# The tail of a cross-attention and mixture-of-experts kernel: another bank for the last outputs, one reduction moved ahead, and the expert mixing dealt out differently

## The edit

Five things, all behind slot 31:

- the outputs of pair 31 go to `sc_bank[0]` (bank 1), and so wait for the exponentials and no more for ScalarE's copy; `norm0` and `down/0` go to bank 6, `out_proj/0` to bank 1;
- VectorE's first reduction for the batch before, `reduce_half(0, 0)`, stands ahead of the reciprocals;
- VectorE mixes the eight experts of tile 1 of the batch before (`mix_before`), ahead of the gates of the last batch; ScalarE no more weighs them and GpSimd no more sums them, but adds VectorE's two rows;
- of the last batch, ScalarE weighs experts 6 and 7 of tile 0 and 4 to 7 of tile 1 (`weigh`), GpSimd sums these, and VectorE mixes six and four (`MIXED`); one addition more follows for each tile;
- `moe3` of the last batch is computed before `moe2`.

```diff
 TAIL_STEPS = [
-    ("norm0", LAST, 1), ("norm1", LAST, 2), ("norm2", LAST, 4), ("norm3", LAST, 5),
-    ("out_proj/0", LAST, 6), ("out_proj/1", LAST, 7),
-    ("h_T/0", LAST, 0), ("down/0", LAST, 1), ("query/0", LAST, 2), ("keyval2/0", LAST, 4),
+    ("norm0", LAST, 6), ("norm1", LAST, 2), ("norm2", LAST, 4), ("norm3", LAST, 5),
+    ("out_proj/0", LAST, 1), ("out_proj/1", LAST, 7),
+    ("h_T/0", LAST, 0), ("down/0", LAST, 6), ("query/0", LAST, 2), ("keyval2/0", LAST, 4),
...
-    ("gate/1", LAST, 4), ("moe2", LAST, 7), ("moe3", LAST, 5),
+    ("gate/1", LAST, 4), ("moe3", LAST, 5), ("moe2", LAST, 7),
 ]
+MIXED = [6, 4]
...
+        def outputs_bank(j):
+            return sc_bank[0] if j == NPAIR - 1 else pv_bank
...
             def times_values(j):
-                if j:
+                if j == NPAIR - 1:
+                    pe.wait_ge(s_exp, 2 * NPAIR)
+                elif j:
                     pe.wait_ge(s_u, j)
...
+            def weigh(t, experts):
+                act.wait_ge(s_y, TT * (LAST - 1) + 1)
+                act.wait_ge(t_gate, t + 1)
+                act.wait_ge(*made(f"moe{2 * t + 1}", LAST))
+                side = side_banks[SIDE[f"moe{2 * t + 1}", LAST][0]]
+                for i in experts:
+                    nc.scalar.activation(moe[:, t, i, :], side[:, D * (i - 4):D * (i - 4) + D], ACT.Copy,
+                                         scale=gate_last[:, t, i:i + 1]).then_inc(t_weigh, 1)
...
             take("moe0", before)
             take("moe1", before)
-            take("moe2", before)
...
             take("h2_T/1", LAST)
-            take("moe3", before)
+            weigh(0, (6, 7))
             gate_exps_tile(1)
+            weigh(1, (4, 5, 6, 7))
...
+                    if i == 4:
+                        dve.wait_ge(t_weigh, 2)
...
+            def mix_before():
+                b = LAST - 1
+                dve.wait_ge(s_gate, TT * (b + 1))
+                dve.wait_ge(*taken("out_proj2", b))
+                dve.wait_ge(s_hn2, b + 1)
+                for i in range(NE):
+                    name = f"moe{2 + i // 4}"
+                    row = xl[:, b % 2, 1, :] if i % 2 else x_in[:, TT * b + 1, :]
+                    if i % 4 == 0:
+                        dve.wait_ge(*made(name, b))
+                    if i == 5:
+                        dve.wait_ge(*taken("moe2", b))
+                    elif i >= 2:
+                        dve.wait_ge(s_mix_before, i - 1 if i < 5 else i - 2)
+                    k = SIDE[name, b][0]
+                    nc.vector.scalar_tensor_tensor(row, side_banks[k][:, D * (i % 4):D * (i % 4) + D],
+                                                   gate[:, 1, i:i + 1], row, ALU.mult, ALU.add)\
+                        .then_inc(s_side_free[k] if i % 4 == 3 else s_mix_before, 1)
...
             def last_batches():
                 before = LAST - 1
+                reduce_half(0, 0)
                 reciprocals(LAST)
-                reduce_half(0, 0)
                 own(reduce_half(0, 1))
...
                 divide_outputs(1).then_inc(t_o2, 1)
+                mix_before()
                 gate_logits(0)
                 gates_tile(0)
                 mix_tile(0, range(0, 4))
                 gate_logits(1)
-                mix_tile(0, range(4, NE))
+                mix_tile(0, range(4, MIXED[0]))
                 gates_tile(1)
-                mix_tile(1, range(NE))
-                add_residuals(nc.vector, dve, 1)
+                mix_tile(1, range(MIXED[1]))
+                own(add_residuals(nc.vector, dve, 1))
+                dve.wait_ge(t_rest, 2)
+                row = x_in[:, TT * LAST + 1, :]
+                nc.vector.tensor_tensor(row, row, moe[:, 1, 4, :], ALU.add).then_inc(t_y[1], 1)
...
-                add_residuals(nc.gpsimd, pool, 0)
-                sum_experts(before, 1)
+                pool.wait_ge(s_mix_before, NE - 2)
+                pool.wait_ge(*taken("moe3", before))
+                row = x_in[:, TT * before + 1, :]
+                nc.gpsimd.tensor_tensor(row, row, xl[:, before % 2, 1, :], ALU.add).then_inc(s_y, 1)
+                pool.wait_ge(t_weigh, 2)
+                nc.gpsimd.tensor_tensor(moe[:, 0, 6, :], moe[:, 0, 6, :], moe[:, 0, 7, :], ALU.add).then_inc(t_rest, 1)
+                own(add_residuals(nc.gpsimd, pool, 0))
+                pool.wait_ge(t_rest, 1)
+                row = x_in[:, TT * LAST, :]
+                nc.gpsimd.tensor_tensor(row, row, moe[:, 0, 6, :], ALU.add).then_inc(t_y[0], 1)
+                pool.wait_ge(t_weigh, 6)
+                own(nc.gpsimd.tensor_tensor(moe[:, 1, 4:6, :], moe[:, 1, 4:6, :], moe[:, 1, 6:8, :], ALU.add))
+                nc.gpsimd.tensor_tensor(moe[:, 1, 4, :], moe[:, 1, 4, :], moe[:, 1, 5, :], ALU.add).then_inc(t_rest, 1)
```

More of the change, by code:

```diff
@@ L432, in xattn_ffn @@
         s_weigh_1a = sem("s_weigh_1a")
+        s_mix_before = sem("s_mix_before")
+        t_gate = sem("t_gate")
+        t_rest = sem("t_rest")
+        t_weigh = sem("t_weigh")
         s_gden = sem("s_gden")
@@ L630, in times_values @@
                         col = 128 * p + DH * h
-                        last = nc.tensor.matmul(pv_bank[DH * h:DH * h + DH, 0:NT], v[:, c, col:col + DH],
+                        last = nc.tensor.matmul(outputs_bank(j)[DH * h:DH * h + DH, 0:NT], v[:, c, col:col + DH],
                                                 e[:, j % 3, h, c, :], start=(c == 0), stop=(c == SC - 1))
@@ L667, in bank_ready @@
                     pass
-                elif 1 <= k <= 2:
+                elif k == 1:
+                    pe.wait_ge(s_u, NPAIR)
+                elif k == 2:
                     pe.wait_ge(s_exp, 2 * NPAIR)
                 elif k == 6:
-                    pe.wait_ge(s_u, NPAIR)
+                    pe.wait_ge(s_u, NPAIR - 1)
                 elif k == 7:
@@ L933, in attention_copy @@
                     act.wait_ge(*taken(f"norm{j % PAIRS // 2}", j // PAIRS - 1))
-                nc.scalar.activation(u[:, j % PAIRS, :], pv_bank[:, 0:NT], ACT.Copy).then_inc(s_u, 1)
+                nc.scalar.activation(u[:, j % PAIRS, :], outputs_bank(j)[:, 0:NT], ACT.Copy).then_inc(s_u, 1)
             def side_taken(slot, pos):
@@ L1244, in add_residuals @@
         def add_residuals(engine, queue, t):
-            queue.wait_ge(s_mix, NE * t + NE)
+            queue.wait_ge(s_mix, sum(MIXED[:t + 1]))
             row = x_in[:, TT * LAST + t, :]
-            engine.tensor_tensor(row, row, xl[:, LAST % 2, t, :], ALU.add).then_inc(t_y[t], 1)
+            return engine.tensor_tensor(row, row, xl[:, LAST % 2, t, :], ALU.add)
         @block.vector
@@ L1474, in gates_tile @@
                 own(nc.vector.reciprocal(gden[:, t:t + 1], gden[:, t:t + 1]))
-                own(nc.vector.tensor_scalar(gate_last[:, t, :], gl[:, t, :], gden[:, t:t + 1], None, ALU.mult))
+                nc.vector.tensor_scalar(gate_last[:, t, :], gl[:, t, :], gden[:, t:t + 1], None, ALU.mult).then_inc(t_gate, 1)
             def gate_logits_of(b):
@@ L1497, in mix_tile @@
                 dve.wait_ge(t_x2, t + 1)
+                dve.wait_ge(t_gate, t + 1)
                 for i in experts:
@@ L1501, in mix_tile @@
                         dve.wait_ge(*made(f"moe{2 * t + i // 4}", LAST))
+                    if i == 4:
+                        dve.wait_ge(t_weigh, 2)
                     if i >= 2:
-                        dve.wait_ge(s_mix, NE * t + i - 1)
+                        dve.wait_ge(s_mix, MIXED[0] * t + i - 1)
                     side = side_banks[SIDE[f"moe{2 * t + i // 4}", LAST][0]]
@@ L1806, in last_batches @@
                 last_residual(1)
-                tokens = x_in[:, TT * before:TT * before + TT, :]
+                row = x_in[:, TT * before, :]
                 pool.wait_ge(*taken("out_proj2", before))
-                nc.gpsimd.tensor_tensor(tokens, tokens, xl[:, before % 2, :, :], ALU.add).then_inc(s_x23, 1)
+                nc.gpsimd.tensor_tensor(row, row, xl[:, before % 2, 0, :], ALU.add).then_inc(s_x23, 1)
                 add_experts(before, 0, (4, 2))
```

## The computation

```python
# x (4, 256, 128), ctx (4, 512, 128), float32; 16 heads of 64 columns in the cross-attention
def _L0_xattn_ref(latents, context, ...):
    q, k, v = layer_norm(latents) @ Wq, *split(layer_norm(context) @ Wkv)
    k = apply_rope(k, cos, sin)
    attn = softmax(clip(einsum('bhnd,bhsd->bhns', q, k) * scale, -11, 11))
    out = einsum('bhns,bhsd->bhnd', attn, v)
    return out @ Wo + bo

def _L0_ffn_ref(x, ...):
    h = _rmsnorm(x, gamma1)
    q = (h @ Wq + bq).reshape(b, t, 16, 8)
    k, v = split(((h @ Wdown + bdown) @ Wup + bup).reshape(b, t, 16, 16))
    att = softmax(einsum('bthd,btgd->bthg', q, k) / sqrt(8))      # over the heads of one token
    x = x + (einsum('bthg,btgd->bthd', att, v).reshape(b, t, D) @ Wo + bo)
    h2 = _rmsnorm(x, gamma2)
    gate = softmax(h2 @ Wg + bg)                                  # 8 experts
    return x + einsum('btd,edf,bte->btf', h2, We, gate)

x = x + _L0_xattn_ref(_layernorm(x), ctx, ...)
x = x + _L0_ffn_ref(_layernorm(x), ...)
```

## Baseline

| what | us |
| --- | --- |
| median of 3 runs (lowest, highest) | 317.58 (317.51, 318.62) |
| the profiled execution: its time, its span | 318.85, 317.0 |
| TensorE busy, share of the span | 295.0, 93% |
| VectorE, ScalarE, GpSimd busy, share | 241.6, 76%; 164.0, 52%; 208.6, 66% |
| TensorE starts the outputs of pair 31 | 276.57 |
| VectorE starts the four multiplications of the last batch | 279.56 |
| VectorE mixes expert after expert of the last tile, from, to | 311.71, 313.87 |
| VectorE adds its two rows, and ScalarE's queue issues that store | 313.91, 314.39 |
| GpSimd's sums of four, two and one expert of the tile before (chain of waits) | 1.23, 0.74, 0.46 |

### Profiler output for the unedited kernel

The page is one execution under the profiler, slowest core; times in us unless marked ns, Lnnn a source line. Parts: engine busy times, 40 slices in busy tenths (PEclk is TensorE's granted clock), DMA queues, the critical chain, the costliest instruction groups (busy, mean ns, idle before and its releaser), DMA issues.

```text
span 317.0 us, 6676 instructions
## 1 busy us (share of the span) xinstructions
PE 295.0 (93%) x2514; PEld 206.9 (65%) x2514; DVE 241.6 (76%) x448; ACT 164.0 (52%) x326; POOL 208.6 (66%) x207
## 2 busy tenths in 40 slices
PE   6888999999999999998999999999999999899983
PEld 6776576666668766665777676566786665486651
DVE  2985997675884849899888788977647699687856
ACT  2446456667443735573425555874426468404741
POOL 5445875765572839786645777498927588868764
PEclk9999999999999999999999999999999999999998
DMA  7563412111210111111111112011101100000001
GB/s 207 169 160 90 134 44 68 52 35 46 58 26 9 38 31 35 36 33 33 35 35 33 28 27 50 13 40 37 32 19 33 47 7 2 0 19 0 3 0 33
DMA packets 16319, 14.24 MB, mean 45 GB/s; under 512 B 4832, under 2 KB 11808, under 8 KB 16288
## 3 DMA queue, kind: packets, MB, share of 16 engines
q1 hardware_dynamic: 14992, 13.49, 16.2%
q10 hardware_dynamic: 1296, 0.33, 0.5%
HBM read 4.89 MB, written 0.52 MB: 17 GB/s over the span
## 4 chain that ended last, share of the span: by engine, by line
PE 54%; DVE 20%; issue 7%; POOL 5%; ACT 5%; DMA 4%; SPq 3%; POOLq 0%; ACTq 0%; DVEq 0%
PE pv L631 12%; PE sc L617 10%; PE sums L652 7%; PE side L738 4%; PE pj_k L555 3%; SPq L522 3%; DVE ks L1262 3%; PE side L814 2%; PE pj_k L557 2%; PE pj_k L556 2%; DMA kswap<-ksin 2%; DMA sin_in<-in_L_xattn_sin_dram 2%; DVE ksin L1326 2%; ACT e L926 2%; POOL e L1768 1%
## 5 line engine op out<-in xcount | busy, mean ns | idle before, releaser
L1768 POOL TENSOR_SCALAR e<-e 128x1024 f32<-128x1024 f32 x64 | 71.6, 1118 | 64.2 <-ACT e L926 56.8
L926 ACT ACTIVATE e<-sc 128x1024 f32<-128x1024 f32 x64 | 65.6, 1025 | 31.3 <-PE sc L617 31.2
L617 PEld LDWEIGHTS sc<-qs,ks 64*128 64x128 f32 x768 | 49.6, 185 | 25.9 <-issue 24.0
L617 PE MATMUL sc<-qs,ks 64*128 64x256 f32 x768 | 62.5, 294 | 2.3 <-ACT e L926 2.2
L631 PE MATMUL pv<-e,v 128*64 128x256 f32 x512 | 62.3, 385 | 1.6 <-POOL e L1768 1.1
L1761 POOL TENSOR_TENSOR krot<-kcos,kswap 128x512 f32<-128x512 f32 x32 | 45.7, 1429 | 9.4 <-DMA kswap<-ksin 7.6
L631 PEld LDWEIGHTS pv<-e,v 128*64 128x64 f32 x512 | 34.1, 136 | 24.0 <-issue 6.8
L934 ACT ACTIVATE u<-pv 128x256 f32<-128x256 f32 x32 | 12.4, 386 | 61.6 <-PE pv L631 61.6
L1262 DVE TENSOR_TENSOR ks<-krot,ks 128x512 fp32r<-128x512 f32 x32 | 32.4, 1012 | 0.1
L1326 DVE TENSOR_TENSOR ksin<-pj_k,sinT 128x512 f32<-128x512 f32 x32 | 21.9, 685 | 3.8 <-PE pj_k L557 3.5
L918 ACT ACTIVATE v<-pj_k 128x512 f32<-128x512 f32 x28 | 16.5, 600 | 13.9 <-PE pj_k L557 13.5
(11 more groups left out here) (293 smaller groups left out, 578.1 us busy)
## 6 DMA issues: line engine op xcount, KB each, us to landing
kswap<-ksin SPq DMA_DIRECT2D x126, 64.0 KB, 2.0
ctx_in<-in_ctx_dram SPq DMA_DIRECT2D x4, 256.0 KB, 3.5
prod<-in_L_xattn_Wkv_dram SPq DMA_DIRECT2D x2, 512.0 KB, 6.3
x_in<-in_x_dram SPq DMA_DIRECT2D x1, 512.0 KB, 6.4
prod<-in_L_xattn_Wq_dram SPq DMA_DIRECT2D x1, 512.0 KB, 7.2
wo<-in_L_xattn_Wo_dram SPq DMA_DIRECT2D x1, 512.0 KB, 4.4
fwe<-in_L_ffn_We_dram SPq DMA_DIRECT2D x1, 512.0 KB, 4.4
out_dram<-x_in SPq DMA_DIRECT2D x3, 128.0 KB, 1.8
```

What stands on the lines that cost most here:

```text
L617: last = nc.tensor.matmul(sc[:, h, c * NT:(c + 1) * NT], ks[rows, j % 3, k_part, chunk], qs[rows, j % 2, q_part, :], start=(k_part + q_par ...
L926: nc.scalar.activation(e[:, j % 3, :, 2 * half:2 * half + 2, :].rearrange("p h c n -> p h (c n)"), sc[:, :, :], ACT.Exp, scale=SCALE).then ...
L1768: nc.gpsimd.tensor_scalar(a, a, EXP_HIGH, EXP_LOW, ALU.min, ALU.max).then_inc(s_clip, 1)
```

## Measured

About level: a run takes 0.44% less time than it did.

| | before | after |
| --- | --- | --- |
| median, us (22 runs each) | 318.35 | 316.9 |
| lowest, highest | 317.12, 319.99 | 316.06, 318.01 |
| ratio, 95% interval | | 0.9956 (0.9941 to 0.997) |
| span of the profiled execution | 317.0 | 314.6 |

The account below looks back on a forecast made before the run. Behind slot 31 TensorE was taken to bound the kernel until the last tiles' gates, then VectorE and GpSimd together; front 0.6 + end 0.4 = 1.0 us off 317.58 gave 316.6 us, range 315.8 to 317.4.

Parts of the forecast that it names:

- The front's mechanism: Front of the tail: another bank removes TensorE's wait for ScalarE's copy before pair 31; moving one VectorE reduction keeps the gain.
- the front's term: Front of the tail: whole tail about 0.55 us earlier, 0.6 with what the output projection no longer waits for.
- the forecast held 0.05: Output projection in the tail: its ended waiting raises the front's gain from about 0.55 to 0.6 us.
- The end's 0.4: End of the kernel: GpSimd's sums of 2.60 go; last store issued at 314.4 instead of 314.77, 0.4 us less.
- the forecast's terms make 2.94: Behind tile 1's gates: weighings 1.14, GpSimd's sums 0.74 and 0.46, VectorE's addition about 0.45, three hand-offs near 0.05.
- The strongest counter-case: Before the last gates: mixing ahead overruns VectorE's idle 2.67 us, delaying both tiles' gates 0.5 us or more; hand-offs exceed 0.05.
- the 318.2 us forecast: Whole kernel's time if mixing ahead delays the gates and the new hand-offs each cost more than 0.05 us.
- the second expert bank limits VectorE: End, tile 1: VectorE cannot gain more by its smaller share, as this bank is made only at 311.66.

## Review

### Why the prediction of 1.0 us came near, and where its terms were mis-sized

The prediction was 1.0 us less: 0.6 from the front of the tail and 0.4 from its end. Measured were 1.4 us (ratio 0.9956, 0.9941 to 0.997). The predicted time, 316.6 us, lies nearer to the measured 316.9 than the gain does to its own, and that is luck: it was counted from 317.58, the median of three runs, while the 22 runs of the kernel before have 318.35. The main cause is the front: with the other bank for pair 31's outputs and the reduction ahead of the reciprocals, and nothing else, the kernel took 0.997 (0.9957 to 0.9982) of the time before, and 0.95 us less from the last sums to the end of the execution ("the last sums" are TensorE's last 32 matmuls that add up the exponentials; every stretch below starts with them). The changed mixing of the experts alone brought 0.37, by its trace (ratio 0.9981, 0.996 to 1.0002).

**The front's mechanism was right.** The prediction said that TensorE's wait for ScalarE's copy would go, that it would be lost again if VectorE stayed late, and that the reduction moved into idle time prevents this. All three hold: the other bank alone brought nothing (44.83 us from the last sums to the end, 44.81 before; ratio 0.9999), the reduction moved alone 0.16 (44.65), both 0.95. It was not a sum of two gains, but two late engines ahead of one product.

**The size of the front's term failed: 0.6 forecast, 0.97 measured.** The prediction took the idle time in TensorE's row, 0.58, as all that the wait costs. Start to start, the matmuls of pairs 30 and 31 lay 2.52 us apart and lie 1.77 apart now: 0.75. The 0.17 between is the end of pair 30's row: its 16 matmuls are put down with 1.95 us both times, but after the change pair 31 starts 1.77 behind their start, in that row's last 0.18, and before it could not. The ends of matmuls are modelled in this profile; the starts, which give the 0.75, are not. The Trainium skill, "TensorE: Matmul & The Clock Gate", section "Step-by-step: what each phase is for", says that the drain of one matmul overlaps the fill of the next, and an isolated one can't hide it; the trace agrees in kind, with 0.17 us at this one stop. The output projection, whose matmuls had waited for VectorE's multiplications, gave another 0.19 (2.14 to 1.95 us), where the forecast held 0.05.

**The end's 0.4 came out in total (0.41), but by luck, of other parts.** The prediction put the whole 0.4 ahead of the last store: GpSimd's sums for the batch before would go, and a chain from the gates of tile 1 over ScalarE and GpSimd to VectorE would issue the store at 314.4. Up to the issue only 0.14 came. The gates were assumed ready near 311.5, "as now"; but the row of before ends at 311.23 + 0.46 = 311.69, and after they were ready at 309.65, which is 311.64 on the clock of before (the last sums were 1.02 and the front 0.97 earlier): 0.14 later than assumed. They came no earlier than that although VectorE had two experts fewer in front of them, since it waited 0.42 us for ScalarE. The chain behind the gates took 2.99 us (309.65 to 312.64), where the forecast's terms make 2.94: four hand-offs of 0.07 to 0.10 us and 0.04 to the issue, 0.38 in all, instead of three of 0.05, made up in part by VectorE's last addition, which took 0.29 instead of 0.45. The other 0.27 us the prediction put at nothing: the last store was one of 128 KB and is one of 64 KB, and the end of the kernel comes 1.96 us after its issue instead of 2.23. With nothing changed but that store split by tiles, on its old queue, it came 1.91 us after the issue and the issue itself stood where it was, 42.58 us behind the last sums.

**That the shares were dealt out is not what helps at the end.** The prediction counted the changed end as a whole. With the batch before mixed ahead by VectorE, but all 16 experts of the last batch left on VectorE too, the stretch was 43.18 us, 0.25 shorter than with six of them given to ScalarE and GpSimd (43.43). This is read from one trace of each; by the times the two are not told apart (0.9948, 0.9931 to 0.9965, against 0.9956, 0.9941 to 0.997). So, one after the other: the front 44.81 to 43.86, the batch before taken off GpSimd 43.86 to 43.18 (0.40 at the issue, 0.28 in the smaller last store), the dealing out back to 43.43. Four weighings, 1.14 together, two sums of 0.72 and 0.46, an addition of 0.29 and the hand-offs are a longer chain than eight mixings, one every 0.26 us, and one addition, however evenly the work is spread.

**A rival for the end that no run tested is the order of GpSimd's work before the change.** Its sums for the batch before started at 311.61, behind an addition for the last batch that waited 3.62 us for VectorE; ScalarE had weighed the experts by 308.95 + 1.14 = 310.09. An estimate from these rows: with the sums first, and SyncE's two last stores swapped with them, they (2.60) and the addition behind them (0.45) end near 313.3 instead of 314.74, and VectorE's store of 64 KB, issued at 314.39, is the last one, 0.38 earlier than the last one was. That is most of what mixing the batch ahead brought, so what is shown is that taking GpSimd's sums off the end helps, and not that VectorE has to do them.

**The strongest counter-case, VectorE's idle stretch overrun,** did not come: of its 2.67 us 0.60 were left before the gates of tile 0. Nor does the 318.2 us forecast for it follow from the terms named: gates 0.5 us late and somewhat longer hand-offs, on top of 316.6, stay well under the 1.6 us that it takes. That the second expert bank limits VectorE held as well: it waited 0.16 for it before tile 1's first mixing.

### What to carry to other kernels

Where two engines prepare one product, look up how late each is before a wait of one is taken away: here both fixes together brought 0.95 us, and singly 0 and 0.16. Compare start-to-start times of the work on either side of a TensorE wait, not the idle time alone. At the end of a kernel count the chain, hand-offs and the size of the last store included, and not the engines' shares: a smaller last store and no second engine in the chain were worth more than balanced work.

### What the runs showed of the hardware

VectorE's additions of two SBUF rows of 128x128 depend on what GpSimd does. In the kernel after, the one at 312.31, with GpSimd idle, took 0.29 us; the one at 310.98, begun 0.03 us after a sum of GpSimd, took 0.85 and ended 0.16 after that sum (311.83 against 311.67). The same addition of VectorE's two rows took 0.45 before the change, begun 0.16 behind the start of GpSimd's last sum (313.75), and 0.29 with all mixing of the last batch on VectorE and GpSimd idle. The gates' multiplication of eight elements a partition took 0.23 us for tile 0 (306.47), with GpSimd idle, and 0.45 for tile 1 (309.20), beside GpSimd's addition at 309.18; so it was in all eight traces (0.45 or 0.46), but no run moved that addition away. The mixings, whose one input lies in PSUM, kept 0.26 from start to start whether GpSimd worked (tile 1 before the change, 311.71 to 313.53, within its sums) or not (tile 1 with all mixing on VectorE). The Trainium skill, "SBUF — State Buffer", section "SBUF: two separate sides", states that a VectorE operation in a 2-port mode, or with two SBUF inputs against a GpSimd operation that reads SBUF, and GpSimd's share a pair of ports that the first holds exclusively while the other is fully blocked. The trace agrees in that the addition of 0.85 us ended behind the sum, though 0.16 behind it and not its whole 0.29; GpSimd's times are rough in this profile. The long addition cost nothing, as VectorE had to wait for GpSimd's next sum anyway; the 0.22 us of the gates lie on the chain that ended last in the kernel after. In the kernel before, where the same row took 0.46, that chain ran through GpSimd's sums and not through the gates.

A last store of 64 KB instead of 128 was worth some 0.3 us of the time from issue to end: 2.23 to 2.26 us in four traces with 128 KB last, 1.91 to 2.00 in four with 64 KB. The Trainium skill, "DMA: Bandwidth & Descriptors", section "Anatomy of one DMA — SWDGE (gpsimd) path", gives for GpSimd's DMAs a fixed 2.0 us and bytes over 436 GB/s; by that 64 KB would be an estimated 0.15 us. For these stores, from other queues, the measurement decides.
